# Gating slot sums in four row groups at once, copied out of PSUM by two engines, second batch scaled by GpSimd

**Profiler page.** The page is one execution under the profiler, slowest core; times in us unless marked ns, Lnnn a source line. Parts: engine busy times, 40 slices in busy tenths (PEclk is TensorE's granted clock), DMA queues, the critical chain, the costliest instruction groups (busy, mean ns, idle before and its releaser), DMA issues. The chain is left out here.

```text
span 1548.9 us, 26798 instructions
## 1 busy us (share of the span) xinstructions
PE 1359.6 (88%) x9528; PEld 1086.0 (70%) x9528; DVE 901.4 (58%) x1847; ACT 700.7 (45%) x1480; POOL 424.6 (27%) x343
## 2 busy tenths in 40 slices
PE   4389999999889995789999999999999999999844
PEld 2266666666667773578878878888888788887633
DVE  7637767777766563755655546647456566473234
ACT  5366555565425542454543544535545445353100
POOL 3604334443442221222222232222222322221100
PEclk9999999999989995999999999999999999999977
DMA  2000000000003325032442522523526225336887
GB/s 39 0 1 22 22 21 12 22 22 22 22 23 127 115 110 189 14 98 82 125 126 72 166 74 81 168 79 90 152 71 174 76 80 157 81 91 189 249 275 259
DMA packets 150887, 146.95 MB, mean 95 GB/s; under 512 B 9553, under 2 KB 145842, under 8 KB 150802
## 3 DMA queue, kind: packets, MB, share of 16 engines
q1 hardware_dynamic: 146450, 139.53, 30.2%
q10 hardware_dynamic: 4352, 6.29, 1.1%
HBM read 91.26 MB, written 41.94 MB: 86 GB/s over the span
## 5 line engine op out<-in xcount | busy, mean ns | idle before, releaser
L1864 POOL TENSOR_TENSOR x_w1l<-x_w1r,x_w1h 128x1024 fp32r<-128x1024 f32 x64 | 151.9, 2373 | 375.7 <-ACT x_w1h L1760 375.7
L1822 ACT ACTIVATE x_gl<-pair,x_b1T 128x512 f32<-128x512 f32 x128 | 88.0, 687 | 252.4 <-PE pair L1509 251.4
L1684 DVE SCALAR_TENSOR_TENSOR x_av<-pair,x_b1T,x_gl 128x512 f32<-128x512 f32 x128 | 95.8, 750 | 160.9 <-ACT x_gl L1822 160.9
L1525 PE MATMUL pair<-x_w2r,x_av 128*128 128x192 f32 x1024 | 177.9, 327 | 6.9 <-DVE x_av L1684 6.3
L1525 PEld LDWEIGHTS pair<-x_w2r,x_av 128*128 128x128 f32 x1024 | 167.0, 190 | 15.1 <-DVE x_av L1684 8.0
L1505 PE MATMUL pair<-x_sAh,x_w1h 128*128 128x512 f32 x256 | 113.3, 442 | 9.9 <-POOL x_w1l L1864 7.0
L817 DVE RECIPROCAL a_rden<-a_den 96x512 f32<-96x512 f32 x32 | 107.0, 3343 | 2.7 <-ACT a_den L960 2.7
L1506 PE MATMUL pair<-x_sAl,x_w1h 128*128 128x512 f32 x256 | 101.1, 395 | 0.0
L1508 PE MATMUL pair<-x_sB,x_w1h 128*128 128x512 f32 x256 | 100.8, 394 | 0.0
L1507 PE MATMUL pair<-x_sAh,x_w1l 128*128 128x512 f32 x256 | 100.7, 393 | 0.0
L1509 PE MATMUL pair<-x_sB,x_w1l 128*128 128x512 f32 x256 | 100.4, 392 | 0.0
(11 more groups left out here) (212 smaller groups left out, 3002.9 us busy)
## 6 DMA issues: line engine op xcount, KB each, us to landing
x_w1r<-in_L_ffn_w SPq DMA_DIRECT2D x64, 256.0 KB, 3.2
x_w1r<-in_L_ffn_w SPq DMA_DIRECT2D x128, 128.0 KB, 3.1
yn_d<-a_qp SPq DMA_DIRECT2D x16, 768.0 KB, 3.4
x_w2r<-in_L_ffn_w SPq DMA_DIRECT2D x32, 384.0 KB, 3.3
x_oS<-x_os SPq DMA_DIRECT2D x128, 96.0 KB, 2.2
c_o2b<-o_d SPq DMA_DIRECT2D x16, 768.0 KB, 9.8
arena<-yn_d SPq DMA_DIRECT2D x14, 768.0 KB, 6.6
h_d<-a_h SPq DMA_DIRECT2D x16, 384.0 KB, 2.4
```

What stands on the lines that cost most here:

```text
L1525: ins = mm(out, av[:, (NHC * e + h) % (NHC + 2), cols], w2r[e % 2][:, h, :], start=h == 0, stop=h == NHC - 1)
L1684: v.scalar_tensor_tensor(av[:, n % (NHC + 2), :], bank[n % 2][:, :], b1T[:, c:c + 1], gl[n % 2][:, :], ALU.add, ALU.mult).then_inc(u_act, 1)
L1822: f_(gl[n % 2][:, :], bank[2 + n % 2][:, :], ACT.Gelu_apprx_tanh, bias=b1T[:, c:c + 1]).then_inc(u_gl, 1)
L1864: p.tensor_tensor(w1l[j % 2][:, :, :, :].rearrange("p a c n -> p (a c n)"), w1r[j % 2][:, :, :, :].rearrange("p a c n -> p (a c n)"), w1h[ ...
```

**Old kernel.**

| what | value |
|---|---|
| time, median of three | 1548.31 us |
| profiled execution: its own time, its span | 1550.71 us, 1548.9 us |
| PE, DVE, ACT, POOL busy over the span | 88%, 58%, 45%, 27% |
| gating loop, first slot sum to last (L745) | 451.2 to 594.1 us |
| one step of it, from one L745 at 500.69 us to the same one at 509.93 us | 9.24 us |
| ACT busy, DVE busy, POOL busy in 19 us of it (515 to 534) | 9.41, 11.71, 4.42 us |
| ACT L1010, mean ns of a square, of its accumulator read | 334, 211 |
| ACT copy of 96x1024 (L991), exp of 128x512 (L1003), mean ns | 1012, 597 |
| DVE L893, four rows of 192 | 1.39 us |
| last DT of the loop starts, last L893 starts and lasts | 585.69 us; 597.15 us, 1.39 us |
| first load of the next stage, its first matmul | 602.36 us, 605.92 us |

**Reference program.**

```python
xn = _l2norm(x) * scale * gamma_in
xg = xn.reshape(b, G, g, d)                        # g = 64 tokens, d = 192
phi = _l2norm(slots1) * scale
logits1 = jnp.einsum('bGgd,esd->bGges', xg, phi)   # e*s = 128 slots
disp1 = jax.nn.softmax(logits1, axis=2)
comb1 = jax.nn.softmax(logits1.reshape(b, G, g, E1 * S1), -1)
slots = jnp.einsum('bGgd,bGges->bGesd', xg, disp1)
yn = _l2norm(slots) * scale * gamma2[None, None, :, None, :]
```

**Modification.** The four row groups of both batches now share two rounds `h`. Round 0 does groups 0 and 1 of batch 0 and groups 2 and 3 of batch 1, round 1 the others, so that the four row groups of a round write four different banks and need no wait between them. A step's sums are then copied from PSUM to SBUF, batch 0 by ScalarE and batch 1 by VectorE. ScalarE squares all eight rows from the copies in one go, GpSimd takes one power for eight, VectorE scales batch 0, and GpSimd scales batch 1 in two passes of 768 elements. `SLOTS` of the next step waits for the copies alone. `XNT` of step i+2 stands ahead of the slot sums.

```diff
@@ -512,6 +512,9 @@
     sr = sb("sr", [P, 2, GQ])
     sqj = kp[:, :, :, :].rearrange("p t h m -> p (t h m)")[:, 0:2 * GQ * XW].rearrange("p (b q d) -> p b q d", b=2, q=GQ)
     xnT = [fs[i][0:F, :, :, :].rearrange("p r a n -> p (r a n)") for i in two]
+    cp = [t.rearrange("p (q d) -> p q d", q=GQ) for t in
+          (va[:, :, :, :, :].rearrange("p r b t d -> p (r b t d)")[:, 0:GQ * XW],
+           fs[2][:, :, :, :].rearrange("p r a n -> p (r a n)")[:, 0:GQ * XW])]
     yn = [qp[i][:, :, :, :, :, :].rearrange("p c g r b n -> p (c g r b n)")[:, 0:2 * GQ * D] for i in two]
 
     s_init = sem("at_init")
@@ -523,10 +526,11 @@
     s_hb, s_h2 = sem("hb_ready"), [sem(f"h2_stored{i}") for i in two]
     h_bs, h_mv, h_ve, h_f, h_xc, h_xn = (sem(n) for n in ("h_bs", "h_mv", "h_ve", "h_f", "h_xc", "h_xn"))
     t_mm, t_ev, l_mm, lT_mm = sem("xnT_mm"), sem("xnT_ev"), sem("logits_mm"), sem("logitsT_mm")
-    c_mx, c_sub, d_mx, d_sub = sem("c_max"), sem("c_sub"), sem("d_max"), sem("d_sub")
+    l_mx, c_sub, d_sub = sem("gate_max"), sem("c_sub"), sem("d_sub")
     cT_mm, dT_mm, c_exp, d_exp = sem("cT_mm"), sem("dT_mm"), sem("c_exp"), sem("d_exp")
-    sl_half = sem("sl_half")
-    sl_mm, sl_sq, sl_r, sl_y = sem("sl_mm"), sem("sl_sq"), sem("sl_r"), sem("sl_y")
+    sl_mm, sl_sq, sl_r = sem("sl_mm"), sem("sl_sq"), sem("sl_r")
+    sl_cp, sl_y = [sem(f"sl_copied{b}") for b in two], [sem(f"sl_y{b}") for b in two]
+    sl_x = sem("sl_scaled")
     s_cT, s_yn = [sem(f"combT_stored{i}") for i in two], [sem(f"yn_stored{i}") for i in two]
     block = ctx.enter_context(nc.Block())
     INIT = 5
@@ -544,6 +548,12 @@
     def slots(b, q):
         return bank[4 + 2 * b + q % 2][:, (q // 2) * XW:(q // 2 + 1) * XW]
 
+    def both_slots(b):
+        return pair[2 + b][:, :].rearrange("p (u n) -> p u n", u=2)[:, :, 0:2 * XW]
+
+    def place(q):
+        return 2 * (q % 2) + q // 2
+
     @block.sync
     def _(sp):
         def store_h2(n):
@@ -554,7 +564,8 @@
         def store_gates(i):
             sp.wait_ge(c_exp, i + 1)
             sp.dma_start(g["combT_d"].rearrange("(n b) p s -> n p b s", b=2)[i], cT[i % 2][:, :, :]).then_inc(s_cT[i % 2], 16)
-            sp.wait_ge(sl_y, 2 * i + 2)
+            for b in two:
+                sp.wait_ge(sl_y[b], i + 1)
             sp.dma_start(g["yn_d"].rearrange("t e s b q d -> t (e s) (b q d)")[i], yn[i % 2]).then_inc(s_yn[i % 2], 16)
 
         for n in range(NI):
@@ -729,24 +740,23 @@
                 ins = tr(bank[3][:, t * P:(t + 1) * P], ld[:, t, :], ident)
             ins.then_inc(dT_mm, 1)
 
-        def SLOTS(i, b):
-            if b == 0:
+        def SLOTS(i, h):
+            if h:
+                pe.wait_ge(sl_mm, 2 * i + 1)
+            else:
                 pe.wait_ge(d_exp, i + 1)
-            if i:
-                pe.wait_ge(sl_y, 2 * (i - 1) + b + 1)
-            elif b == 0:
-                pe.wait_ge(kv_ev, NI)
-            else:
-                pe.wait_ge(y_g, 2 * NI)
-            for h in two:
-                for r in two:
-                    for q in (2 * h, 2 * h + 1):
-                        rows = slice(32 * q, 32 * q + 32)
-                        ins = mm(slots(b, q), dT[i % 2][rows, 2 * b + r, :], xn[rows, 2 * i + b, r, :],
-                                 start=r == 0, stop=r == 1)
-                if h == 0:
-                    ins.then_inc(sl_half, 1)
-                    pe.wait_ge(sl_half, 2 * i + b + 1)
+                if i:
+                    for b in two:
+                        pe.wait_ge(sl_cp[b], i)
+                else:
+                    pe.wait_ge(kv_ev, NI)
+                    pe.wait_ge(y_g, 2 * NI)
+            for r in two:
+                for q in range(GQ):
+                    b = (q // 2 + h) % 2
+                    rows = slice(32 * q, 32 * q + 32)
+                    ins = mm(slots(b, q), dT[i % 2][rows, 2 * b + r, :], xn[rows, 2 * i + b, r, :],
+                             start=r == 0, stop=r == 1)
             ins.then_inc(sl_mm, 1)
 
         XNT(0)
@@ -759,9 +769,9 @@
             if i + 1 < NI:
                 LOG(i + 1)
                 LOGT(i + 1)
-            SLOTS(i, 0)
             if i + 2 < NI:
                 XNT(i + 2)
+            SLOTS(i, 0)
             if i + 1 < NI:
                 CT(i + 1)
             SLOTS(i, 1)
@@ -865,8 +875,8 @@
         def comb(i):
             b = bank[2].rearrange("p (t n) -> p t n", t=4)
             dve.wait_ge(l_mm, i + 1)
-            v.reduce_max(mx[:, :], b, AX.X).then_inc(c_mx, 1)
-            dve.wait_ge(c_mx, i + 1)
+            v.reduce_max(mx[:, :], b, AX.X).then_inc(l_mx, 1)
+            dve.wait_ge(l_mx, 2 * i + 1)
             if i:
                 dve.wait_ge(cT_mm, i)
             v.tensor_tensor(lc[:, :, :], b, mx[:, :].unsqueeze(2).to_broadcast([P, 4, P]), ALU.subtract).then_inc(c_sub, 1)
@@ -875,8 +885,8 @@
             dve.wait_ge(lT_mm, i + 1)
             for b in two:
                 ins = v.reduce_max(md[:, b, :], bank[3][:, b * S:(b + 1) * S].rearrange("p (r q w) -> p q r w", r=R, q=GQ), AX.XY)
-            ins.then_inc(d_mx, 1)
-            dve.wait_ge(d_mx, i + 1)
+            ins.then_inc(l_mx, 1)
+            dve.wait_ge(l_mx, 2 * i + 2)
             if i:
                 dve.wait_ge(dT_mm, i)
             for b in two:
@@ -885,15 +895,20 @@
                                       md[:, b, :].unsqueeze(1).unsqueeze(3).to_broadcast([P, R, GQ, 32]), ALU.subtract)
             ins.then_inc(d_sub, 1)
 
-        def yn_(i, b):
-            dve.wait_ge(sl_r, 2 * i + b + 1)
-            if b == 0 and i >= 2:
+        def copy_(i):
+            dve.wait_ge(sl_mm, 2 * i + 2)
+            if i:
+                dve.wait_ge(sl_x, i)
+            v.tensor_copy(cp[1][:, :, :].rearrange("p (u t) n -> p u (t n)", u=2), both_slots(1)).then_inc(sl_cp[1], 1)
+
+        def yn_(i):
+            dve.wait_ge(sl_r, i + 1)
+            if i >= 2:
                 dve.wait_ge(s_yn[i % 2], 16 * (i // 2))
             for q in range(GQ):
-                ins = v.scalar_tensor_tensor(yn[i % 2][:, (GQ * b + q) * D:(GQ * b + q + 1) * D],
-                                             slots(b, q)[:, 0:D], sr[:, b, q:q + 1], g2r[:, :],
-                                             ALU.mult, ALU.mult)
-            ins.then_inc(sl_y, 1)
+                ins = v.scalar_tensor_tensor(yn[i % 2][:, q * D:(q + 1) * D], cp[0][:, place(q), 0:D],
+                                             sr[:, 0, place(q):place(q) + 1], g2r[:, :], ALU.mult, ALU.mult)
+            ins.then_inc(sl_y[0], 1)
 
         comb(0)
         disp(0)
@@ -902,9 +917,9 @@
                 comb(i + 1)
                 disp(i + 1)
             if i:
-                yn_(i - 1, 1)
-            yn_(i, 0)
-        yn_(NI - 1, 1)
+                yn_(i - 1)
+            copy_(i)
+        yn_(NI - 1)
 
     @block.scalar
     def _(act):
@@ -1002,13 +1017,19 @@
                 act.wait_ge(sl_mm, 2 * (i - 2) + 2)
             f(dT[i % 2][:, :, :].rearrange("p t n -> p (t n)"), bank[3], ACT.Exp).then_inc(d_exp, 1)
 
-        def ss_(i, b):
-            act.wait_ge(sl_mm, 2 * i + b + 1)
+        def copy_(i):
+            act.wait_ge(sl_mm, 2 * i + 2)
             if i:
-                act.wait_ge(sl_r, 2 * (i - 1) + b + 1)
-            for q in range(GQ):
-                ins = f(sqj[:, b, q, :], slots(b, q), ACT.Square, scale=float(D ** -0.5),
-                        accum_out=ssq[:, b, q:q + 1])
+                act.wait_ge(sl_y[0], i)
+            f(cp[0][:, :, :].rearrange("p (u t) n -> p u (t n)", u=2), both_slots(0), ACT.Copy).then_inc(sl_cp[0], 1)
+
+        def ss_(i):
+            if i:
+                act.wait_ge(sl_r, i)
+            for b in two:
+                act.wait_ge(sl_cp[b], i + 1)
+                for q in range(GQ):
+                    ins = f(sqj[:, b, q, :], cp[b][:, q, :], ACT.Square, scale=float(D ** -0.5), accum_out=ssq[:, b, q:q + 1])
             ins.then_inc(sl_sq, 1)
 
         xnT_(0)
@@ -1016,14 +1037,14 @@
         comb(0)
         disp(0)
         for i in range(NI):
-            ss_(i, 0)
-            if i + 1 < NI:
-                comb(i + 1)
             if i + 2 < NI:
                 xnT_(i + 2)
             if i + 1 < NI:
+                comb(i + 1)
+            copy_(i)
+            if i + 1 < NI:
                 disp(i + 1)
-            ss_(i, 1)
+            ss_(i)
 
     @block.gpsimd
     def _(pool):
@@ -1083,15 +1104,29 @@
             if 0 <= m < NI:
                 rs_(m)
 
-        def sr_(i, b):
-            pool.wait_ge(sl_sq, 2 * i + b + 1)
+        def sr_(i):
+            pool.wait_ge(sl_sq, i + 1)
             if i:
-                pool.wait_ge(sl_y, 2 * (i - 1) + b + 1)
-            p.tensor_tensor(sr[:, b, :], ssq[:, b, :], half[:, 0:GQ], ALU.pow).then_inc(sl_r, 1)
+                pool.wait_ge(sl_y[0], i)
+            p.tensor_tensor(sr[:, :, :].rearrange("p b q -> p (b q)"), ssq[:, :, :].rearrange("p b q -> p (b q)"),
```

(18 more changed lines are left out.)

**Forecast.** The prediction took TensorE to bound the gating loop: 1548.3 us, less 25.2 for shorter slot-sum calls over 15 steps, plus 3.5 for a longer loop end, gives about 1527 us, range 1518 to 1541.

**Effect.** The edit cost 1.4% of the run time.

The changed kernel takes 1570.05 us (median of four runs, 1564.33 to 1574.25) where the kernel before, on the same chip, takes 1547.93 us (1544.26 to 1549.18): ratio 1.0142, 95% interval 1.0113 to 1.017. It is 1.4% slower; the forecast was 1527 us. The medians differ by 22.1 us, the spans of the two profiled executions, 1568.0 and 1548.9 us, by 19.1.

What follows compares the result with a forecast made beforehand.

Steps and rivals of the forecast that it cites:

- TensorE limits the loop: Gating loop: TensorE is the limit, 18.73 of 19 us busy at full clock, against VectorE 11.71 and ScalarE 9.41.
- Four row groups overlap: Slot sums in the gating loop: a call falls from 1.84 to 1.0 us (0.85 to 1.2), saving 1.68 us a step.
- the 64 ns that had been read off half a call: Slot sums: spacing of 128-column weight loads, from eight in 0.63 us; sixteen would cost about 1.0 us.
- GpSimd's times of 1.7 us for the power and 1.8 for a pass: Gating step: GpSimd's power of 8 about 1.7 us, two scaling passes 1812 ns each, 5.3 us in all.
- ScalarE's sum of 5.5 us a step: Gating loop: ScalarE's work comes to about 5.5 us, to fit a step of 7.55 us.
- "VectorE to about 5.2" us a step: Gating loop: VectorE's work comes to about 5.2 us, to fit a step of 7.55 us.
- "stays behind TensorE, with little slack in the copy buffers": Gating loop: the chain of copy, eight squares, power and scaling does not limit the 7.55 us step.
- The longer end of the loop, 3.5 us: Last gating step: buffer wait, squares, longer power and 3.6 us of GpSimd delay the next stage about 3.5 us, once.
- The way named for a slower result: Slot sums: 32-row loads or in-order issue leave TensorE no gain, the longer tail stays, 1552 us; slower given 0.06.
- the sum of the prediction: Whole kernel: 1548.3 less 25.2 us saved over 15 gating steps, plus 3.5 at the loop's end, about 1527 us.

**Why the prediction was wrong.**

The prediction was 1527 us (1518 to 1541), 0.87 for faster; measured were 1570.05 against 1547.93 us.

The main cause: VectorE's four scalings of batch 0 now read the sums and gamma2 both from SBUF, and a scaling that meets one of GpSimd's new scaling passes ends only after it. Four of them took 4.27 us a step instead of 1.39. They stand in a loop over a single copy buffer (copy 0.81 us, exp of the turned logits 0.59, eight squares 2.9, power 1.64, scalings 4.27), which closes in 10.17 us where TensorE would need 7.3; the step was 9.24 us before. With the passes of GpSimd merely started after VectorE's scalings, the scalings took 1.41 us and the kernel 1536.36 us; with VectorE scaling both batches and GpSimd none it took 1526.59 us. With a second copy buffer and the scalings still at 4.27 us it took 1538.91 us, so the single buffer was the way by which the stall reached TensorE.

The Trainium skill, "SBUF — State Buffer", section "Who interferes with whom", says that a VectorE instruction with two SBUF inputs contends with a GpSimd instruction that reads SBUF, and that one with at most one SBUF input, outside the 2-port modes, does not. Both halves agree with the runs here: 4.27 us for four scalings with two inputs in SBUF, 1.39 us with the sums read from PSUM, each beside a pass of GpSimd.

Point by point:

- TensorE limits the loop, 18.73 of 19 us busy: right for the kernel before, and again with VectorE scaling both batches (19.00 of 19). In the changed kernel it waits for the loop over the copy buffer, up to 2.6 us in some steps.
- Four row groups overlap, a slot-sum call falls from 1.84 to about 1.0 us, 25 us over the loop: right in kind, somewhat low in size. A call took 0.87 us, 1.94 us saved a step. The sixteen loads took 0.64 us in all, about 31 ns apart and not the 64 ns that had been read off half a call, with two row groups; why the spacing halved with four was not tested.
- GpSimd's times of 1.7 us for the power and 1.8 for a pass: 1.64, 1.47 and 1.81. Right but for the first pass, which was shorter; ScalarE's sum of 5.5 us a step came out at 5.7.
- "VectorE to about 5.2" us a step: this is the step that failed. It took the scalings at the 1.39 us that they had from PSUM with GpSimd idle. The length was read from a row, but the neighbours that the instruction had there were not: in the kernel before, in the steps looked at, nothing ran on GpSimd beside them, and one of their operands was in PSUM. The four took 2.9 us more a step than that, and VectorE was busy for 8.03 us of the step from 504.38 to 514.55 us.
- The longer chain "stays behind TensorE, with little slack in the copy buffers": the slack was named and not priced. With the scalings at the length assumed for them, the loop over the copy buffer is 10.17 - 4.27 + 1.39, about 7.3 us, as long as TensorE's own step; anything added to it had to show in full.
- The longer end of the loop, 3.5 us: the two last distances between stores sum to 20.06 us (10.17 and 9.89) against 15.11 before (7.75 and 7.36), 5 us more, the stall included; how much of that the longer chain alone would have cost, no run separates. Nearly all the rest of the 17.3 us is 13 steps with 0.94 us more each.
- The way named for a slower result (32-row loads or in-order issue leave TensorE without gain, 1552 us) was not it: TensorE gained all that was hoped for, and the loss lay in the engines behind.

Where the stall is absent, with VectorE scaling both batches, the kernel took 1526.59 us in its one run, with the prediction at 1527. That bears out the saving on TensorE, but the close match is partly luck. The loop's last store came 26.4 us earlier than in the kernel before (572.14 against 598.58 us), where the sum of the prediction had 21.7; this kernel has no passes of GpSimd at the end of its loop, for which part of the 3.5 us had been put down, and what follows its last store was 2.3 us longer.

Of the 19.1 us between the two profiles, some 1.8 come behind the loop's last store. That is within what the unchanged rest varies by: from the first load of the next stage to the end, the profiles of the kernel before, the changed one and the four experiments show 942.9 to 948.9 us (946.5 before, 948.3 after the change). For the same reason a few us of the differences between the experiments' times need not come from the loop. Left open: how a pass of GpSimd and a two-operand instruction of VectorE settle who goes first was not tried; in the step shown VectorE's record begins 0.04 us before GpSimd's and still ends after it.

**What to carry to other kernels.**

Work moved to GpSimd has to be priced together with what VectorE does at that moment: an instruction of VectorE with two operands in SBUF beside a GpSimd pass may take as long as the pass. Either keep one of its operands in PSUM (here that freed the scalings but made TensorE wait for them, and the kernel took 1579.22 us), or order the two by a wait, which here won 34 us, or leave all of it to VectorE, where eight scalings took 2.8 us against 4.27 for four. And when a buffer is moved off the limiting engine's path, add up the loop that closes over the new buffer; if it is as long as the limiting engine's step, a second buffer comes first.

**What the runs showed of the hardware.**

- Each of two scalings in a step lasted until 0.22 us after the end of a GpSimd pass (1.73 and 1.97 us, against 0.41 with the passes put behind the scalings), while the passes kept 1.47 and 1.81 us: one side bore all of it. The Trainium skill, "SBUF — State Buffer", section "Who interferes with whom", says that issue order decides who blocks. These rows don't bear that out as far as they go: the record of the blocked scaling begins at 510.19 us and that of the pass at 510.23, and it is so in each of the ten steps whose first scaling is in the trace as a record of its own. Whether the start of a record is the moment of issue, no run shows.
- Four row groups of 32 rows with 128 columns of weights each load and multiply at once: sixteen loads in 0.64 us, sixteen fp32 records of 193 columns in 0.87 us from one call to the next operation, 54 ns each; four column groups take 45 ns each in the last stage.
- GpSimd's power costs by the element: 1007 ns for 4 on each partition, 1639 for 8, 3088 for 16.
- TensorE's clock fell to its lower level in the changed kernel's loop, where it waited 2.6 us in some steps (granted clock 0.82 from 515 to 534 us): the four fp32 records of 512 columns behind such a wait (`LOGT`) took 3.78 us instead of 1.88. That cost nothing where TensorE was not in the loop that set the step. With batch 0 scaled from PSUM, TensorE was in it: a step took 9.81 us at a granted clock of 1.00 and 12.05 us at 0.78, and 11.18 us in the mean.
